# The queries' inverse norms moved from a multiplication onto scale and bias of the exponential, with new tables of order

## The chip, the cores and the metric

The kernel runs on one Trainium2 chip, as one program on all 8 cores. Each core computes one sequence of the batch on its own; the cores exchange nothing. The time of a run is the device time of its slowest core, in microseconds (us). The engines are named as in the profile: PE is TensorE (matrix products, PEld its weight loads), DVE is VectorE, ACT is ScalarE, POOL is GpSimd, and SP is the engine that here only issues DMA transfers.

## The reference, cut to what matters

Two layers on a sequence of 512 tokens of width 128. The first (local attention with 16 heads and a latent branch, a mixture of 8 experts, a linear recurrence) is not changed. The second has a feed-forward place that holds two small transformer layers of its own; the change lies in their attention:

```python
q = l2norm(q) * qs                     # 8 heads of 64
k = l2norm(k) * ksc
q, k = rotary_xpos(q, k)
bq = q.reshape(b, h, w, 64, d) * 8.0   # windows of 64 tokens
sim = einsum('bhwid,bhwjd->bhwij', bq, bk)   # keys of the window and of the one before it
sim = where(mask, -max, sim)
attn = softmax(sim, axis=-1)
out = einsum('bhwij,bhwjd->bhwid', attn, bv)
```

`l2norm(t)` is `t / max(|t|, 1e-12)`. The norm of a query is one number for each token and head. It can be multiplied onto the query, or onto that query's row of scores.

## The kernel before, in words

Each core keeps its sequence as 4 tiles of 128 tokens. After the first layer and the recurrence the two small layers run as four **parts** j = 0 to 3: part j is layer j // 2 on half j % 2 of the tokens (256 tokens, 2 tiles, 4 windows). One part goes through these steps:

- `h_made`, `qk`, `v`: PE makes queries and keys in four **units** u (even: queries of a tile, odd: its keys), each 128 x 512, and the values.
- ACT squares each unit (`square`, L984). DVE's `parts` (L1935, L1937, L1940) makes the two products of the rotation and sums the squares by head into `ss`. POOL adds the two products (`rotated`, L773) into `qr`.
- DVE's `root_step` (L1953 to L1971) turns a tile's 16 sums into 16 inverse norms `inv` in 11 small dependent instructions.
- POOL multiplies the queries by `inv` (`scaled_queries`, L781), DVE the keys (`scaled_keys`, L1980). Both need the 11th root step.
- PE turns queries and keys (L1506); ACT copies the turned queries into a block-diagonal tile `q_bd` (L1001) and the keys into `room` (L997).
- For each of 4 windows: PE makes scores for 4 pairs of heads (L1369 adds the mask, L1372), DVE takes the negated maximum (L1989), ACT takes four exponentials with their sums (L1012), DVE the reciprocal (L1996), POOL multiplies the probabilities (`weights`, L789), PE turns them (L1385), ACT copies (L1021), PE multiplies by the values (L1407), DVE copies out (L2004).
- `wo` (L1422), `y_mid` (L2027), a shift (L1430, L1432), a layer norm (L1861 to L1872 on DVE, L753 on POOL), `f_made` (L1441), ACT's `f_cols` (L1031), `ga` (L1449, L1455), ACT's Gelu (L1040), DVE's `mlp` (L2050), `w2` (L1464), `y_out` (L2058), which starts the part two later.

In a score tile a partition holds one head of a pair and one query of the window: partition 64a + q is head 2n + a, query q. In `inv` the partition is the token. So an inverse norm lies on another partition than its row of scores.

Nothing decides the order at run time but semaphores. Each engine walks through numbered steps, and the tables `POOL_AT`, `ACT_AT`, `PE_AT` and `DVE_AT` say at which step of that engine each piece stands; an engine whose next instruction waits holds up all behind it. Two further tables, `ZEROS_IN_PAIR` and `ZEROS_IN_LAYER`, say how many products of zeros (L1091, 128 x 512, results thrown away) PE does ahead of a pair of the first attention or of a place in a part. Exp and Gelu need different tables in ACT; a table is loaded by itself ahead of a function that lacks it, and small activations on `table_of` (L1055, L1057) can be placed to load one early.

The function loaded with Exp in the windows reads

```python
last = A.activation(probs[...], ps[...], ACT.Exp,
                    bias=wmax[:, w % 4, n:n + 1], accum_out=wmax[:, w % 4, 4 + n:5 + n])
```

## Time and profile before

| | |
|---|---|
| median of 2 runs | 273.55 us (273.44 to 273.65) |
| the profiled execution | 273.29 us, slowest core's span 271.5 us |
| spans of the 8 cores | 262.1 to 271.5 us |
| mean granted PE clock of the cores | 0.918 to 0.974 of full speed |
| busy: PE, DVE, ACT, POOL | 92%, 69%, 57%, 56% |
| by time: loads and first attention | 0 to about 75 us |
| experts, with the recurrence at their end | about 75 to 170 us |
| the four parts | about 137 to 270 us |

The profile shows one core, the slowest, in one execution. Busy time is a share of the whole span; the stages have different limits, so each stage is read from its own stretch: which instruction waited last, and for whom. The granted clock is a share of 2.4 GHz, and in this trace it is 1.0 or 0.5 at any moment; a mean between them says for how long which held. Times in a timeline count from the start of the core's own span.

### The profile page before, as it was taken

How to read it: one execution, taken by the hardware profiler on the slowest of the kernel's cores; microseconds unless marked ns; L12 is line 12 of the kernel's file. 1: busy time of each engine (PE TensorE's matmuls, PEld its weight loads, DVE VectorE, ACT ScalarE, POOL GpSimd, SP SyncE). 2: the span in 40 equal slices, each digit the busy share in tenths (PEclk: the TensorE clock that was granted, in tenths of full speed). 3: DMA queues.
4: the chain of work that ended last, by engine and by line, in shares of the span. 5: the costliest groups of instructions: out<-in, count | busy, mean ns of one | idle time of the engine just before them, and what ended most of it. 6: DMA issues, size and time to landing. Idle time of an engine off the chain costs nothing.

```text
span 271.5 us, 5359 instructions; the slowest of 8 cores (262.1 to 271.5 us)
## 1 busy us (share of the span) xinstructions
PE 250.3 (92%) x1770; PEld 189.3 (70%) x1770; DVE 187.3 (69%) x562; ACT 155.3 (57%) x453; POOL 151.2 (56%) x209
## 2 busy tenths in 40 slices
PE   6788999999999999999999998897989999888787
PEld 2545686767678789888866896554567876358675
DVE  2798957266776576576689675699998644985443
ACT  3675555542657445444553787273796783348635
POOL 3769843382549576776846865262656450617440
PEclk9999555555799999999999999999999999999999
DMA  5999910000000000000000100002110000030000
GB/s 139 308 332 341 344 64 2 0 0 2 0 4 1 2 0 0 2 0 4 1 0 1 39 2 2 1 0 53 27 40 2 0 4 0 0 77 4 19 2 21
DMA packets 3531, 12.51 MB, mean 46 GB/s; under 512 B 432, under 2 KB 1712, under 8 KB 2864
## 3 DMA queue, kind: packets, MB, share of 16 engines
q1 hardware_dynamic: 3360, 12.04, 14.4%
q8 instruction: 14, 0.23, 0.3%
q10 hardware_dynamic: 144, 0.13, 0.2%
q14 instruction: 13, 0.11, 0.1%
HBM read 10.33 MB, written 0.26 MB: 39 GB/s over the span
## 4 chain that ended last, share of the span: by engine, by line
PE 57%; DVE 18%; issue 8%; ACT 7%; POOL 6%; DMA 3%; SPq 0%; ACTq 0%; DVEq 0%; POOLq 0%
PE ps L1217 6%; PE ps L1204 6%; PE ps L1205 6%; PE ps L1111 4%; PE ps L1128 4%; DVE rope_b L1937 3%; DVE rope_a L1935 3%; PE ps L1372 3%; DVE ss L1940 3%; PE ps L1091 3%; DMA pack_attention<-in_attention 3%; ACT rings L1012 3%; PE ps L1142 2%; PE ps L1506 2%; PE ps L1422 2%
## 5 line engine op out<-in xcount | busy, mean ns | idle before, releaser
L741 POOL TENSOR_TENSOR low<-low,wqk 128x256 f32<-128x256 f32 (+1 forms) x48 | 35.0, 739 | 23.3 <-PE ps L1217 12.7
L917 ACT ACTIVATE low<-ps 128x256 f32<-128x256 f32 (+1 forms) x48 | 18.5, 386 | 32.1 <-PE ps L1205 24.3
L659 POOL TENSOR_TENSOR rings<-rings,pack_attention 128x512 f32<-128x512 f32 x16 | 20.9, 1305 | 22.1 <-ACT rings L882 21.9
L1759 DVE SCALAR_TENSOR_TENSOR low<-low,ps 128x256 f32<-128x256 f32 (+1 forms) x48 | 19.9, 417 | 19.1 <-ACT wqk L918 19.0
L1204 PE MATMUL ps<-xt,gate_w 128*128 128x256 f32 (+1 forms) x96 | 29.4, 387 | 0.7 <-DVE low L1759 0.7
L773 POOL TENSOR_TENSOR qr<-rope_a,rope_b 128x512 f32<-128x512 f32 x16 | 20.2, 1270 | 16.8 <-DVE ss L1940 16.7
L873 ACT ACTIVATE rings<-ps,maxes 128x128 f32<-128x128 f32 x64 | 19.6, 369 | 16.8 <-DVE maxes L1633 16.8
L1217 PEld LDWEIGHTS ps<-down_w,low 128*128 128x128 f32 (+1 forms) x192 | 26.4, 191 | 3.5 <-issue 1.2
L1205 PE MATMUL ps<-xt,up_w 128*128 128x256 f32 (+1 forms) x96 | 28.6, 379 | 0.0
L1217 PE MATMUL ps<-down_w,low 128*128 128x128 f32 (+1 forms) x192 | 27.6, 276 | 0.1
L789 POOL TENSOR_TENSOR rings<-rings,wmax 128x512 f32<-128x512 f32 x16 | 16.9, 1062 | 14.2 <-DVE wmax L1996 14.1
L1012 ACT ACTIVATE rings<-ps,wmax 128x128 f32<-128x128 f32 x64 | 22.8, 379 | 1.3 <-DVE wmax L1989 1.1
L1091 PE MATMUL ps<-any_col,zero_row 128*128 128x512 bf16 x56 | 19.1, 444 | 4.0 <-POOL any_col L632 2.2
L1205 PEld LDWEIGHTS ps<-xt,up_w 128*128 128x128 f32 (+1 forms) x96 | 17.4, 181 | 3.4
L1625 DVE COPY_PREDICATED ps<-pack_attention,ps 128x256 f32<-128x256 int32 x24 | 10.0, 424 | 13.0 <-PE ps L1116 12.8
L1495 PE MATMUL ps<-pack_layer,ht 128*128 128x512 f32 x32 | 16.8, 613 | 1.1 <-ACT ht L968 1.1
L918 ACT COPY wqk<-ps 128x256 f32<-128x256 f32 (+1 forms) x48 | 17.7, 369 | 0.0
L1372 PEld LDWEIGHTS ps<-room,q_bd 128*128 128x128 f32 x128 | 16.8, 192 | 0.9 <-issue 0.3
L1204 PEld LDWEIGHTS ps<-xt,gate_w 128*128 128x128 f32 (+1 forms) x96 | 14.9, 182 | 3.4 <-DVE low L1759 1.8
L984 ACT ACTIVATE room<-ps 128x512 f32<-128x512 f32 x16 | 9.6, 597 | 12.9 <-PE ps L1495 12.9
L781 POOL TENSOR_TENSOR qr<-qr,inv 128x512 f32<-128x512 f32 x8 | 8.7, 1090 | 14.8 <-DVE inv L1971 13.8
L1372 PE MATMUL ps<-room,q_bd 128*128 128x128 f32 x128 | 16.9, 275 | 0.0
(267 smaller groups left out, 609.9 us busy)
## 6 DMA issues: line engine op xcount, KB each, us to landing
pack_layer<-in_layer SPq DMA_DIRECT2D x2, 1557.0 KB, 28.5
down_w<-in_down_w SPq DMA_DIRECT2D x1, 1536.0 KB, 20.3
vte<-vt SPq DMA_DIRECT2D x12, 128.0 KB, 2.3
gate_w<-in_gate_w SPq DMA_DIRECT2D x1, 1408.0 KB, 12.3
up_w<-in_up_w SPq DMA_DIRECT2D x1, 1408.0 KB, 16.1
pack_rear<-in_rear SPq DMA_DIRECT2D x1, 840.0 KB, 21.3
pack_attention<-in_attention SPq DMA_DIRECT2D x1, 690.0 KB, 7.4
qr<-in_rope SPq DMA_DIRECT2D x1, 512.0 KB, 22.6
```

The costliest lines, as they stand in the source:

```text
L659: G.tensor_tensor(p_cur[:, q % 2], pt[:, q % 2], key_before[:].unsqueeze(1).to_broadcast([P, 4, P]), ALU.mult).then_inc(a_cur, 1)
L741: G.tensor_tensor(hid[0:n, k % 2, :], sil[0:n, k % 2, :], up[0:n, k % 2, :], ALU.mult).then_inc(m_hid, 1)
L773: G.tensor_tensor(qr[:, u, :], rope_a[u % 2][:], rope_b[u % 2][:], ALU.add).then_inc(d["rot"], 1)
L873: last = A.activation(prob[:, q % 2, first + a], ps[:, pair_bank(p), a * 2 * P + P:(a + 1) * 2 * P], ACT.Exp, bias=maxes[:, p % 4, a:a + 1])
L917: A.activation(sil[0:n, k % 2, :], ps[0:n, k % 2, 0:TH], ACT.Tanh, scale=0.5)
L1012: last = A.activation(probs[:, w % 4, n * P:(n + 1) * P], ps[:, bank(j, i % 2), n * P:(n + 1) * P], ACT.Exp, bias=wmax[:, w % 4, n:n + 1], ...
L1091: T.matmul(ps[:, bank_, :], zero_row[:], any_col[:].to_broadcast([P, S]), start=True, stop=True)
L1204: T.matmul(ps[0:n, k % 2, 0:TH], gate_w[:, lo:lo + n], xt_h, start=True, stop=True)
L1205: T.matmul(ps[0:n, k % 2, TH:2 * TH], up_w[:, lo:lo + n], xt_h, start=True, stop=True).then_inc(m_made, 1)
L1217: last = T.matmul(ps[:, 2 + ge % 2, i * P:(i + 1) * P], hid[0:n, k % 2, i * P:(i + 1) * P], down_w[0:n, c, :], start=(c % 3 == 0 and i == ...
L1372: last = T.matmul(ps[:, bank_, n * P:(n + 1) * P], q_bd[:, n, w].rearrange("p h q -> p (h q)"), kt[:, n, first:first + P], start=False, st ...
L1759: V.scalar_tensor_tensor(sil[0:n, k % 2, :], sil[0:n, k % 2, :], 1.0, ps[0:n, k % 2, 0:TH], ALU.add, ALU.mult).then_inc(m_silu, 1)
```

## The change

What it does:

- `scaled_queries` is gone from POOL. The turned queries are the rotated ones without their norm; PE waits for `rot` in place of `q_scaled`.
- SP copies the inverse norms of the queries to the partitions of the score tile: four transfers for each tile of tokens (`query_scales`), each of 64 partitions by 4 numbers, so 32 transfers in all. They stand in SP's queue behind the value transfers of their part.
- For that, DVE writes the sums of the queries' squares in another order of heads.
- DVE has a new small instruction for each window (`window_bias`, 16 in all): the negated maximum times the scale, 128 x 4. The first for each tile also waits for the four transfers.
- Each of the 64 exponentials takes a scale by partition in addition to its bias.
- The working tile of the root steps is halved (`nw`, used by parts in turn).
- All four tables of order and both tables of zeros are new, in the first attention and the experts too.

```diff
-ZEROS_IN_PAIR = [2, 0, 1, 3, 0, 0, 3, 0, 0, 0, 0, 1, 0, 0, 0, 0, 0, 0, 0, 0, 0, 1, 0, 1, 0, 0, 0, 0, 0, 0, 0, 0]
-ZEROS_IN_LAYER = [[0, 0, 0, 0, 1, 0, 2, 3], [1, 0, 0, 1, 3, 1, 0, 0], [1, 0, 0, 0, 0, 3, 0, 1], [3, 3, 0, 0, 3, 3, 1, 3]]
+ZEROS_IN_PAIR = [3, 2, 2, 1, 2, 0, 1, 1, 0, 1, 3, 0, 0, 0, 0, 0, 0, 0, 0, 0, 0, 0, 0, 0, 0, 0, 0, 0, 0, 0, 0, 0]
+ZEROS_IN_LAYER = [[0, 0, 2, 0, 1, 1, 1, 0], [0, 1, 2, 0, 1, 1, 0, 1], [1, 0, 0, 0, 2, 0, 1, 2], [3, 1, 1, 3, 0, 0, 0, 3]]
...
-    "rope": [35, 47, 57, 73],
+    "rope": [17, 37, 47, 71],
...
-    "q_scaled": [[89, 91], [108, 109], [115, 119], [131, 132]],
...
-        nw = sb("nw", [P, 4, TT, 2, 16])
+        nw = sb("nw", [P, 2, TT, 2, 16])
-        wmax = sb("wmax", [P, 4, 3 * NP])
+        wmax = sb("wmax", [P, 4, 4 * NP])
+        spread_scale = sb("spread_scale", [P, 4, WH, NP])
+        def q_scale(j, i):
+            return spread_scale[:, j, i, :]
...
+            def query_scales(j, t):
+                sp.wait_ge(d["root"], at(j, "root", ROOT_STEPS * (t + 1)))
+                for q in range(2):
+                    for a in range(2):
+                        src = inv[W * q:W * q + W, j, 16 * t + NP * a:16 * t + NP * a + NP]
+                        sp.dma_start(spread_scale[W * a:W * a + W, j, 2 * t + q, :], src)\
+                            .then_inc(scale_spread[2 * (j % 2) + t], 16)
             for j in range(4):
                 even_values(j)
+                for t in range(TT):
+                    query_scales(j, t)
...
-            def scaled_queries(j, t):
-                u = 2 * t
-                pool.wait_ge(d["root"], at(j, "root", ROOT_STEPS * (t + 1)))
-                pool.wait_ge(d["rot"], at(j, "rot", u + 1))
-                q = qr[:, u, :].rearrange("p (h k) -> p h k", h=8)
-                G.tensor_tensor(q, q, inv[:, j, 8 * u:8 * u + 8].unsqueeze(2).to_broadcast([P, 8, W]),
-                                ALU.mult).then_inc(d["q_scaled"], 1)
...
-                act.wait_ge(d["maxed"], at(j, "maxed", i + 1))
+                act.wait_ge(d["scaled"], at(j, "scaled", i + 1))
...
-                                        bias=wmax[:, w % 4, n:n + 1], accum_out=wmax[:, w % 4, 4 + n:5 + n])
+                                        scale=q_scale(j, i)[:, n:n + 1], bias=wmax[:, w % 4, 12 + n:13 + n],
+                                        accum_out=wmax[:, w % 4, 4 + n:5 + n])
...
-                    name = "k_scaled" if u % 2 else "q_scaled"
-                    pe.wait_ge(d[name], at(j, name, u // 2 + 1))
+                    if u % 2:
+                        pe.wait_ge(d["k_scaled"], at(j, "k_scaled", u // 2 + 1))
+                    else:
+                        pe.wait_ge(d["rot"], at(j, "rot", u + 1))
...
-                last = V.tensor_reduce(ss[:, j, 8 * u:8 * u + 8], h8(squares[u % 2]), AX_X, ALU.add)
-                last.then_inc(d["parts"], 1)
+                sums_ = ss[:, j, 8 * u:8 * u + 8]
+                if i == 0:
+                    sums_ = sums_.rearrange("p (a n) -> p n a", a=2)
+                    by_head_ = squares[u % 2].rearrange("p (n a k) -> p n a k", n=NP, a=2)
+                else:
+                    by_head_ = h8(squares[u % 2])
+                V.tensor_reduce(sums_, by_head_, AX_X, ALU.add).then_inc(d["parts"], 1)
...
+            def window_bias(j, i):
+                w = WH * (j % 2) + i
+                dve.wait_ge(d["maxed"], at(j, "maxed", i + 1))
+                if i % 2 == 0:
+                    dve.wait_ge(scale_spread[2 * (j % 2) + i // 2], 64 * (j // 2 + 1))
+                V.tensor_tensor(wmax[:, w % 4, 12:16], wmax[:, w % 4, 0:4], q_scale(j, i),
+                                ALU.mult).then_inc(d["scaled"], 1)
```

**Place 1: PE in the first attention.** From the product that makes the latent queries (L1266) on: L1091 are the zeros, L1111 the scores of a pair of heads, L1128 the turning of probabilities, L1272 the latent scores. Before:

```order
L1266 MATMUL ps<-xt,pack_attention 32x512
L1091 MATMUL ps<-any_col,zero_row 128x512 x3
L1111 MATMUL ps<-qk 128x128 x2
L1272 MATMUL ps<-rk_bd,vte 128x256 x4
L1111 MATMUL ps<-qk 128x128 x2
L1128 MATMUL ps<-pack_first,rings 128x128 x4
L1111 MATMUL ps<-qk 128x128 x2
L1128 MATMUL ps<-pack_first,rings 128x128 x4
L1091 MATMUL ps<-any_col,zero_row 128x512 x3
```

And now (the same operations are L1098, L1118, L1135 and L1279):

```order
L1273 MATMUL ps<-xt,pack_attention 32x512
L1098 MATMUL ps<-any_col,zero_row 128x512 x2
L1118 MATMUL ps<-qk 128x128 x2
L1098 MATMUL ps<-any_col,zero_row 128x512
L1118 MATMUL ps<-qk 128x128 x2
L1135 MATMUL ps<-pack_first,rings 128x128 x4
L1098 MATMUL ps<-any_col,zero_row 128x512 x2
L1118 MATMUL ps<-qk 128x128 x2
L1279 MATMUL ps<-rk_bd,vte 128x256 x4
L1118 MATMUL ps<-qk 128x128 x2
L1098 MATMUL ps<-any_col,zero_row 128x512
L1118 MATMUL ps<-qk 128x128 x2
```

The zeros, two runs of three before, are spread in ones and twos between the pairs, and the first turning stands ahead of the latent scores.

**Place 2: ACT at the end of part 2's windows.** `rings,wmax` is a window's exponentials, `up_w` is `f_cols`, `gate_w` the Gelu of part 1. Before:

```order
L1012 ACTIVATE rings,wmax<-ps,wmax 128x128 x4
L1031 ACTIVATE up_w<-ps,pack_rear 128x256
L1012 ACTIVATE rings,wmax<-ps,wmax 128x128 x4
L1021 COPY room<-ps 128x512
L1040 ACT_TABLE_LOAD
L1040 ACTIVATE gate_w<-ps,pack_rear 128x256 x2
L1040 ACTIVATE gate_w<-ps,pack_rear 85x256
L1021 COPY room<-ps 128x512
```

And now:

```order
L1018 ACTIVATE rings,wmax<-ps,wmax,spread_scale 128x128 x4
L1038 ACTIVATE up_w<-ps,pack_rear 128x256
L1028 COPY room<-ps 128x512
L1047 ACT_TABLE_LOAD
L1047 ACTIVATE gate_w<-ps,pack_rear 128x256 x2
L1047 ACTIVATE gate_w<-ps,pack_rear 85x256
L1062 ACTIVATE table_of<-eps 128x1 x2
L1018 ACT_TABLE_LOAD
L1018 ACTIVATE rings,wmax<-ps,wmax,spread_scale 128x128 x4
```

The last window's exponentials stand behind the Gelu, with a load of the Exp table between. In part 3 it is alike: before, the Gelu of part 2 stands ahead of all four windows; now it stands between the first and the second, again with a load on each side.

**Place 3: DVE between the third unit of part 3 and its keys.** Before:

```order
L2027 TENSOR_TENSOR down_w<-y,ps 128x256
L1935 TENSOR_TENSOR rope_a<-ps,rope_c 128x512
L1937 TENSOR_TENSOR rope_b<-ps,rope_s 128x512
L1940 TENSOR_REDUCE ss<-room 128x8
L1953 TENSOR_SCALAR ss<-ss 128x16
L1861 BN_STATS stats_r<-down_w 128x6
L1861 BN_STATS stats_r<-ps 128x6
L1861 BN_STATS stats_r<-down_w 128x6
L1861 BN_STATS stats_r<-ps 128x6
L1864 BN_AGGR mv_r<-stats_r 128x2 x2
L1935 TENSOR_TENSOR rope_a<-ps,rope_c 128x512
```

And now (the unit is L1944, L1946, L1955, the root steps L1967 to L1985, `y_mid` is L2050, the keys L1994, the layer norm L1870):

```order
L1944 TENSOR_TENSOR rope_a<-ps,rope_c 128x512
L1946 TENSOR_TENSOR rope_b<-ps,rope_s 128x512
L1955 TENSOR_REDUCE ss<-room 128x8
L1981 SCALAR_TENSOR_TENSOR inv<-nw,inv 128x16
L2050 TENSOR_TENSOR down_w<-y,ps 128x256
L1973 TENSOR_TENSOR nw<-inv 128x16
L1983 SCALAR_TENSOR_TENSOR nw<-nw,ss 128x16
L1985 SCALAR_TENSOR_TENSOR inv<-nw,inv 128x16
L1994 TENSOR_TENSOR qr<-qr,inv 128x512
L1870 BN_STATS stats_r<-down_w 128x6
```

The statistics of part 2's layer norm, and its four normalising instructions behind them, stood between the units; now they stand behind part 3's first keys.

## Rows read from the trace of the kernel before

**Rows 1.** Page of the slowest core: busy time, clock by slices, loads.

```profile
PE 250.3 (92%) x1770; PEld 189.3 (70%) x1770; DVE 187.3 (69%) x562; ACT 155.3 (57%) x453; POOL 151.2 (56%) x209
...
PEclk9999555555799999999999999999999999999999
...
pack_layer<-in_layer SPq DMA_DIRECT2D x2, 1557.0 KB, 28.5
```

**Rows 2.** Spans and mean granted clock of cores.

```profile
core 1: 270.7 us, clock 0.937
core 2: 262.1 us, clock 0.974
core 3: 271.5 us, clock 0.918
```

**Rows 3.** Core 2, 50 to 70 us: busy PE, PEld, DVE, ACT, POOL; clock.

```profile
50.00:70.00 20.00, 18.06 (x205) 13.63 (x207) 17.20 (x53) 12.80 (x39) 12.54 (x12) 1.00 0.01 2
```

**Rows 4.** The same stretch of core 3, the slowest.

```profile
50.00:70.00 20.00, 20.00 (x147) 14.64 (x139) 11.15 (x30) 7.94 (x24) 9.73 (x8) 0.50 0.00 1
```

**Rows 5.** Timeline of PE, core 3: start, us, line, tiles, idle before.

```profile
27.77 1.09 PE L1128 MATMUL ps<-pack_first,rings 128*128 128x128 f32 x4 [1.32 <-ACT rings L882]
...
36.59 3.43 PE L1287 MATMUL ps<-rv_bd,vt 128*128 128x16 f32 x16
```

**Rows 6.** Groups by line from 150 us: busy, mean ns, idle before.

```profile
L1012 ACT ACTIVATE rings<-ps,wmax 128x128 f32<-128x128 f32 x64 | 22.8, 379 | 1.3 <-DVE wmax L1989 1.1
...
L781 POOL TENSOR_TENSOR qr<-qr,inv 128x512 f32<-128x512 f32 x8 | 8.7, 1090 | 14.8 <-DVE inv L1971 13.8 <-DVE ss L1953 0.9
```

**Rows 7.** Groups of ACT, forms apart: line 1031, scale and bias by partition.

```profile
L1031 ACT ACTIVATE up_w<-ps,pack_rear 128x128 f32<-128x128 f32 x2 | 0.9, 458 | 4.4 <-PE ps L1441 4.4
```

**Rows 8.** Timeline of ACT: a table load and the three gelus of a half.

```profile
220.29 1.28 ACT L1040 ACT_TABLE_LOAD   x1
...
240.71 1.33 ACT L1040 ACTIVATE gate_w<-ps,pack_rear 128x256 f32<-128x256 f32 x3 [1.22 <-PE ps L1449]
```

**Rows 9.** Line 612 of SP's queue: issue times and landing.

```profile
L612 SPq DMA_DIRECT2D vte<-vt x6: 576/582/583, 152.2 to 239.3; - x6
...
DMA to landing us min/median/max: 2.3/2.3/2.4
```

**Rows 10.** Timeline of DVE: start, us, line, tiles.

```profile
206.66 1.19 DVE L1967 SCALAR_TENSOR_TENSOR inv<-nw,inv 128x16 f32<-128x16 f32 x1
...
228.93 0.68 DVE L1935 TENSOR_TENSOR rope_a<-ps,rope_c 128x512 f32<-128x512 f32 x1
...
230.72 0.68 DVE L1935 TENSOR_TENSOR rope_a<-ps,rope_c 128x512 f32<-128x512 f32 x1
...
240.18 0.18 DVE L1971 SCALAR_TENSOR_TENSOR inv<-nw,inv 128x16 f32<-128x16 f32 x1
240.46 1.56 DVE L1980 TENSOR_TENSOR qr<-qr,inv 128x512 f32<-128x512 f32 x1
```

**Rows 11.** Timeline of POOL beside it.

```profile
206.55 1.26 POOL L773 TENSOR_TENSOR qr<-rope_a,rope_b 128x512 f32<-128x512 f32 x1
...
240.44 1.04 POOL L781 TENSOR_TENSOR qr<-qr,inv 128x512 f32<-128x512 f32 x1 [3.37 <-DVE inv L1971]
```

**Rows 12.** Chain that ended last: start, us, what.

```profile
162.12 1.41 ACT rings L1012 x8
...
164.11 1.31 ACT rings L1012 x7
...
202.26 1.04 POOL qr L781
...
218.30 0.97 ACT rings L1012 x5
...
246.78 1.50 ACT rings L1012 x8
...
256.35 1.05 POOL rings L789
```

More of the change, by code:

```diff
@@ L83 @@
     "scale0": [1],
[L84 to L91 removed]
+    "turn": [3, 4, 5, 8, 9, 10, 11, 13, 16],
@@ L96 @@
[L96 to L102 removed]
+    "skip": [[73], [99]],
+    "y_dev": [[76], [100]],
+    "rot": [[82, 84, 85, 90], [102, 104, 105, 106], [107, 108, 113, 114], [121, 122, 123, 126]],
@@ L239 @@
+    "bias": [[209, 212, 218, 222], [271, 279, 288, 294], [302, 310, 321, 327], [359, 367, 373, 376]],
+    "s_centre": [148],
 }
@@ L2061, in layer @@
                     window_max(j, i)
+                for i in placed(s, DVE_AT["bias"][j]):
+                    window_bias(j, i)
                 for i in placed(s, DVE_AT["sums"][j]):
```

258 lines of the change are left out of this document (126 added, 132 removed), and 20 rows, old and new, of tables (ACT_AT, DVE_AT).

## The prediction, written before the changed kernel ran

> **What bounds the kernel now.** I read the spans of the cores first, then the clock, then the chain of waits, then each engine's timeline at the places where the chain changes engine.
>
> The page shows PE busy 92% of the span, and a clock that stands at half speed in seven and a half of the 40 slices, about 27 to 73 us, with full speed before and after [rows 1]. The cores run the same program, but their spans run from 262.1 to 271.5 us, in the order of their clocks [rows 2]. Where that comes from is one stretch: between 50 and 70 us core 2 has clock 1.00 and PE busy 18.1 of 20 us with 205 products, core 3 has clock 0.50 and PE busy all 20 us with 147 [rows 3, 4]. So on the slowest cores **PE at half clock bounds the first attention**, on the fastest DVE and its neighbours do (DVE 17.2 of 20 us against 11.2). The metric is the slowest core: what helps only a core that kept its clock is worth nothing. The clock fell on core 3 while PE did latent scores and waited 1.3 us for a copy of ACT [rows 5].
>
> From about 75 to 160 us PE is busy throughout in the experts. Behind that come the four parts, where the chain of waits goes from engine to engine: exponentials at 162 and 164 us, POOL's multiplication of queries at 202 us, exponentials at 218 us, DVE's units from 229 us, exponentials at 247 us, POOL's last `weights` at 256 us [rows 12]. There no engine is full; latency in a row of dependent steps counts, and the change works on it.
>
> **The change part by part.** Terms are summed against the profiled execution, 273.3 us (span 271.5 and 1.8 around it), which lies 0.3 under the median of the runs.
>
> *Zeros and the order ahead of 75 us.* The tables hold 56 products of zeros before (11, 12 and 33) and 55 after (11, 16 and 28): nothing. New is that some stand in the stretch in which the clock fell, and that the 1.3 us gap of PE gets work [rows 5]. If the clock falls some us later, what is that worth? Core 1 kept a mean clock of 0.937 against 0.918 and was 0.8 us shorter [rows 2]: the first half of the half-clock time costs little, since PE isn't the bound there. I take **-0.8**; ends 0 and -9.4 (core 2 against core 3), the far end being a rival below. I take the near end since the long run of sixteen products with 16 columns [rows 5] is still there, now with two groups of values behind it instead of zeros.
> One cost I set at nothing: POOL's first rope table now stands ahead of the third `weights` of the first attention, and waits for the layer weights, which land 28.5 us after their issue at about 7 us [rows 1], so at 36 us. Its cover is PE, which now has that third group behind the sixteen small products that end at 40.0 us [rows 5]. Without the cover it would cost up to 2 us.
>
> *The exponentials.* They get a second operand by partition. The trace has no such exponential. An ACTIVATE with scale and bias by partition takes 458 ns for 128x128 [rows 7], one with a bias alone 379 ns [rows 6]: +0.08 us each, 0.32 for a window, 5.1 for all 64. Ends: 0 (all beside other work) and 5.1 (all on the chain). I charge the windows that stand on the chain. Two in part 0 [rows 12]: **+0.6**.
>
> *Parts 1 and 2, from the first units of part 1 to the start of part 3's (228.9 us).* Gains: one window of part 2, 1.5 us, was on the chain ahead of the table load and the Gelu [rows 8, 12] and now stands behind them, -1.5. POOL's multiplication at 202.3 us, 1.0 us on the chain [rows 12], is gone, and ACT's two copies of those queries, 1.2 us ahead of the keys' copy, can be done while DVE still works at the root: -2.2. Costs: ACT is busy without a gap in part 1's windows, so their scales count in full, 4 x 0.32 = 1.3; a load of the Exp table, 1.28 us [rows 8], which lay in a gap of ACT, now stands directly ahead of part 1's first exponentials, +1.3. Sum **-1.1**. Ends: -3.7 (costs hidden) and +2.6 (gains hidden).
>
> *Part 3.* Three pieces. (a) DVE from its first unit at 228.9 us to the end of the first root at 240.4 takes 11.4 us [rows 10]. A unit is 1.8 us (start to start), four are 7.2; ten root steps in a row are about 2.1 and `y_mid` 0.4; the other 1.7 are statistics and normalising, which now come behind the keys, while two window copies and one maximum's worth of waiting, 0.7, come in: -1.0. (b) From the end of that root to the first exponentials at 246.8 us it is 6.4 us [rows 10, 12]. In it the keys' multiplication took 1.56 us, beside POOL's of 1.04 [rows 10, 11]; it falls to about 0.7. The queries are copied ahead, and `ga` stands behind the first scores. But the scales must come: four transfers, issued 0.58 us apart, 2.3 us to landing [rows 9], so 1.7 + 2.3 = 4.0 us, then 0.2 for `window_bias`. I expect the keys' way (0.7, turning 0.5, copy 0.6, scores 1.3, maximum 0.7) to be 3.8 us and the transfers to end last: 4.3, so -2.1. (c) The windows: from 246.8 us to the last `weights` at 256.4 they take 9.6 us [rows 12]. On ACT it is now four windows of 1.5 + 0.32, a load of each table 2.6, the Gelus 1.33 [rows 8], two copies 1.2, and 0.2 for the reciprocal: 12.6, so +3.0. Sum **-0.1**, ends -3.1 and +3.0. A transfer as small as these (64 rows of 16 bytes) isn't in the trace; the nearest is the 128 KB one of rows 9, and I take its time for issue and landing.
>
> By the Trainium skill (DMA: Bandwidth & Descriptors, Specifications) a transfer needs 512 bytes for line rate, and below that goes by read-modify-write. By the rows above, (b) stands as it is, since only 1 KB is moved; by the rule it would be longer, and part of the fourth rival.
>
> *DVE and POOL.* A root step of 0.17 us took 1.19 while POOL ran a sum of 1.26 [rows 10, 11]: a small DVE instruction with both inputs in SBUF waits until POOL is done. Removing 8.7 us of POOL's multiplications [rows 6] takes such waits away (the one of 0.9 us on the chain is in (b)); the 16 new `window_bias` are instructions of the kind that waits, and `weights` of the window before often runs then. Ends: 0 and 16 x 1.0 = 16. POOL is busy 56% of the time [rows 1], by my estimate a third of that in such operations when a maximum ends, so one in five, with 0.5 us left on average; for six windows on the chain that is 6 x 0.2 x 0.5 = 0.6, of which a little goes beside other waits: **+0.5**. The Trainium skill says this as a rule against the change (SBUF — State Buffer, SBUF: two separate sides): the pair of ports is an exclusive lock for the whole instruction. With every one of the 16 meeting a full lock the sum would be 16 us higher.
>
> *Nothing:* the reordered sums (same 128x512), the halved `nw` (DVE alone uses it, in order), one ACT table load more in all. The 32 issues on SP hold up only the value transfers of the next part, which are needed first by that part's windows.
>
> Sum: -0.8 + 0.6 - 1.1 - 0.1 + 0.5 = **-0.9**, 272.4 us for this execution, **272.5** for a median.
>
> **The rivals.**
> 1. *The clock holds, or comes back early, on all eight cores* (22%). The zeros now lie in ones and twos through the stretch where it fell, and core 2 shows that the same later work keeps full clock once it has it. Against it: core 3 kept half speed until about 70 us, and core 1 with a clock of 0.937 must have had it for most of that time too [rows 2], the sixteen small products remain, and no zeros follow them; all eight cores must manage. Core 2's span instead of core 3's, -9.4 in place of -0.8: 263.9; if the clock returns only at about 50 us, the stretch behind it gains what core 2 shows: 147 of 205 products in 20 us is a loss of 5.7 us [rows 3, 4], so 266.8.
> 2. *The gains are taken up* (18%): POOL's multiplication was mostly beside other work (it waited 14.8 us for DVE itself [rows 6]), and scales, loads and port waits count more than charged. All of 5.1 on the chain where I charge 0.6 + 1.3 + 1.3, and port waits of 1.5: +2.9, 275.4.
> 3. *Not what it says*: the norm is off the chain but only the new order moves the time. That would lie inside my range and changes no chance.
> 4. *The scales come late* (8%), and the time is over the one before. DVE waits in order for the four transfers, and behind it stand root steps, maxima and keys of the next tile. In parts 2 and 3 the way by the keys has under 0.5 us to spare in the first window. With a landing of 2.3 + x us each of four such places costs about x; from x = 0.3 on it eats the gain of 0.9, and with x = 2 it gives 272.4 + 8 = 280.
>
> **Numbers.** Forecast 52%, rivals as given. Two per cent, about 5.5 us, is what a measurement of this kernel can tell from no change. Faster by more (under 268.1): rival 1, 22%. Slower by more (over 279.0): rival 4, 8%. Within: 70%. The range reaches over the bounds of the unknown costs and to the middle of rival 1, leaving out its better half and rival 4: 264.5 to 277.
>
> **What will show it.** In the new profile: the clock by slice on all cores (term 1); exponentials of about 460 ns (else 380); the start of part 3's first unit relative to the end of the experts (-1.1); from there 10.4 us to its first root, 4.3 us to its first exponentials, 12.6 us to the last `weights`; `window_bias` at 0.17 us where POOL rests and up to 1.2 where it runs; and who releases it: a transfer in the first window of parts 2 and 3, the maximum otherwise. A slowest core without a half-clock stretch after 50 us would make the forecast wrong, as would a landing over 3 us.

## The result: 11 us slower, outside the range

The changed kernel took 284.71 us (281.19 to 285.24, median of 11 runs), the kernel before 273.55 beside it (10 runs): a ratio of 1.0396, 95% interval 1.0347 to 1.0445. Forecast was 272.5, range 264.5 to 277, with 8% on slower. The profiled execution took 281.9 us. Executions in which one die ran over 1% longer than the other at a lower clock are left out of the ratios, which leaves new_way_old_order, idle_transfers and before_fewer_pair_zeros one or two executions each, so these have a median here and no ratio.

Page of the changed kernel (its slowest core), answering [rows 1, 6]: busy time; clock by slice; the chain by engine; the exponentials and the zeros; the new transfers:

```profile
PE 248.2 (89%) x1769; PEld 188.2 (67%) x1769; DVE 192.9 (69%) x578; ACT 161.3 (58%) x454; POOL 142.4 (51%) x201
...
PEclk9889855559979999999999999999999999999999
...
PE 44%; DVE 21%; ACT 18%; issue 9%; DMA 3%; POOL 2%; SPq 1%; ACTq 0%; DVEq 0%; POOLq 0%
...
L1018 ACT ACTIVATE rings<-ps,wmax,spread_scale 128x128 f32<-128x128 f32 x64 | 28.7, 468 | 4.6 <-DVE wmax L2012 4.5
...
L1098 PE MATMUL ps<-any_col,zero_row 128*128 128x512 bf16 x55 | 18.1, 431 | 2.3 <-POOL any_col L649 2.2
...
spread_scale<-inv SPq DMA_DIRECT2D x32, 1.0 KB, 1.8
```

The exponentials take 468 ns and not 379, ACT holds 18% of the chain, POOL is busy 142.4 us and not 151.2. Spans and mean clock of its cores, answering [rows 2]:

```profile
core 0: 278.5 us, clock 0.939
...
core 3: 274.4 us, clock 0.956
core 4: 273.2 us, clock 0.956
core 5: 280.1 us, clock 0.933
```

The clock is 1.0 or 0.5 at any moment, so a mean of 0.937 over 270.7 us says that the core spent 34 us at half. Two cores with nearly the same mean spent equally long at half, and can be laid side by side; below this is called "at equal clock". Before's core 1 (0.937) took 270.7 us, core 0 of the changed kernel (0.939) 278.5, 7.8 more. Over all runs of this study the median span of cores with a clock of 0.936 to 0.940 is 270.4 us before (76 cores) and 278.2 after (46); at 0.953 to 0.958 it is 265.7 (25) and 273.4 (25). So **some 7.7 us are lost at equal clock**; on cores with a long half-clock stretch (0.915 to 0.922) it is 10.7 (272.1 and 282.8, 20 and 4 cores). The slowest core, which sets the time, is such a one: the median of its clock over the runs was 0.925 before and 0.9125 after.

| From | to | before, core 1 | after, core 0 | difference |
|---|---|---|---|---|
| start | part 0 (its shift matmul) | 133.5 | 135.8 | +2.3 |
| there | part 1 | 38.6 | 39.8 | +1.2 |
| there | DVE's first unit of part 3 | 56.0 | 56.8 | +0.8 |
| there | end of its first root | 11.4 | 10.7 | -0.7 |
| there | its first exponentials | 6.4 | 5.6 | -0.8 |
| there | its last `weights` | 9.6 | 12.7 | +3.1 |
| there | end | 15.2 | 17.1 | +1.9 |

Starts are read from the timelines of PE, DVE, ACT and POOL. Between before's core 4 and after's core 4 (0.955 and 0.956) the same differences stand within 0.2, but for the first, 1.7. From the start of part 0 on the granted clock is full nearly throughout, and the cores agree: all eight of before's trace take 137.1 or 137.2 us from there to their end, and seven of the eight of the changed kernel 142.7 or 142.8 (the eighth, core 2, whose clock falls once more at 168 us, 144.2). So 5.6 us are lost behind the start of part 0, whatever the clock ahead of it did. What is lost ahead of it is less sure: among the four cores of the changed kernel at 0.939 the start of part 0 scatters from 135.2 to 136.2.

### The profile page after: what moved, and what is told of

It reads as the page before. It is cut to its first block, busy times and chain, and to the rows that moved or that the text cites. A ratio compares the mean times of both kernels' runs of the same rounds, so it can differ in the third digit from the quotient of the medians.

```text
span 280.1 us, 5398 instructions; the slowest of 8 cores (273.2 to 280.1 us)
## 1 busy us (share of the span) xinstructions
PE 248.2 (89%) x1769; PEld 188.2 (67%) x1769; DVE 192.9 (69%) x578; ACT 161.3 (58%) x454; POOL 142.4 (51%) x201
## 3 DMA queue, kind: packets, MB, share of 16 engines
q1 hardware_dynamic: 5920, 12.08, 14.2%
## 4 chain that ended last, share of the span: by engine, by line
PE 44%; DVE 21%; ACT 18%; issue 9%; DMA 3%; POOL 2%; SPq 1%; ACTq 0%; DVEq 0%; POOLq 0%
ACT rings L1018 8%; PE ps L1211 5%; PE ps L1212 5%; PE ps L1224 5%; PE ps L1118 3%; PE ps L1135 3%; PE ps L1098 2%; DVE rope_b L1946 2%; DVE ss L1955 2%; PE ps L1247 2%; DMA x_in<-in_x 2%; DVE rope_a L1944 2%; ACT room L1028 2%; PE ps L1471 1%; PE ps L1149 1%
## 5 line engine op out<-in xcount | busy, mean ns | idle before, releaser
L758 POOL TENSOR_TENSOR low<-low,wqk 128x256 f32<-128x256 f32 (+1 forms) x48 | 34.4, 728 | 31.1 <-PE ps L1224 17.0
L797 POOL TENSOR_TENSOR rings<-rings,wmax 128x512 f32<-128x512 f32 x16 | 17.6, 1098 | 34.3 <-DVE wmax L2019 34.2
L676 POOL TENSOR_TENSOR rings<-rings,pack_attention 128x512 f32<-128x512 f32 x16 | 21.5, 1349 | 19.7 <-ACT rings L888 19.7
L1018 ACT ACTIVATE rings<-ps,wmax,spread_scale 128x128 f32<-128x128 f32 x64 | 28.7, 468 | 4.6 <-DVE wmax L2012 4.5
L1212 PE MATMUL ps<-xt,up_w 128*128 128x256 f32 (+1 forms) x96 | 29.5, 389 | 0.0
L790 POOL TENSOR_TENSOR qr<-rope_a,rope_b 128x512 f32<-128x512 f32 x16 | 20.3, 1271 | 17.1 <-DVE ss L1955 17.1
L1224 PEld LDWEIGHTS ps<-down_w,low 128*128 128x128 f32 (+1 forms) x192 | 25.5, 191 | 2.7 <-issue 1.2
L1224 PE MATMUL ps<-down_w,low 128*128 128x128 f32 (+1 forms) x192 | 26.8, 276 | 0.0
L1098 PE MATMUL ps<-any_col,zero_row 128*128 128x512 bf16 x55 | 18.1, 431 | 2.3 <-POOL any_col L649 2.2
L1118 PE MATMUL ps<-qk 32*128 32x256 f32 (+1 forms) x64 | 15.7, 398 | 1.1 <-ACT rings L879 1.1
L1118 PEld LDWEIGHTS ps<-qk 32*128 32x128 f32 x64 | 10.0, 246 | 9.6 <-issue 9.3
```

Source lines behind the costliest of these rows:

```text
L676: G.tensor_tensor(p_cur[:, q % 2], pt[:, q % 2], key_before[:].unsqueeze(1).to_broadcast([P, 4, P]), ALU.mult).then_inc(a_cur, 1)
L758: G.tensor_tensor(hid[0:n, k % 2, :], sil[0:n, k % 2, :], up[0:n, k % 2, :], ALU.mult).then_inc(m_hid, 1)
L790: G.tensor_tensor(qr[:, u, :], rope_a[u % 2][:], rope_b[u % 2][:], ALU.add).then_inc(d["rot"], 1)
L1018: last = A.activation(probs[:, w % 4, n * P:(n + 1) * P], ps[:, bank(j, i % 2), n * P:(n + 1) * P], ACT.Exp, scale=q_scale(j, i)[:, n:n + ...
L1098: T.matmul(ps[:, bank_, :], zero_row[:], any_col[:].to_broadcast([P, S]), start=True, stop=True)
L1118: last = T.matmul(both[:, a, (0 if qb else P):2 * P], qk[slot, u, qb * P:(qb + 1) * P].bitcast(F32R), qk[slot, u + 2, first:(qb + 1) * P]. ...
```

## Experiments

Theory: the new way of the norm costs more than charged, because each longer exponential, each hop to `window_bias` and each port wait lies on the chain. First rival: the new order costs. Second: the clock of the slowest core. "Front" below is all that stands ahead of part 0, the first attention and most of the experts.

**Way and order apart.** `new_way_old_order` has the diff's functions and before's tables (zeros too):

```
 POOL_AT: "q_scaled" taken out
 DVE_AT: "bias" (j, i) right behind "max" (j, i), all else in before's order
```

> Scale and bias as in the change, all four orders and the zeros as in the kernel before (each window_bias right behind its maximum; the queries' multiplication gone from POOL). Theory 'the new way costs': the windows that stand on the chain in the old order (2 + 4 + 3 + 4 of 16) each lose 0.32 us by longer exponentials and 0.2 by window_bias, 6.8 us, less 1.0 for POOL's multiplication and 1 for port waits: 4.8 over the kernel before, about 278.4. Theory 'the new order costs': the way alone is worth at most +2, about 275.5, and the other 9 of the 11 us belong to the order.

283.86 us (282.21 to 285.99, 5 runs; before 273.62). Not 278 and not 275: the way alone is 10 us slower. At equal clock it is 8.2 (0.966 to 0.971: 271.9 against 263.7) or 8.6 (0.936 to 0.940: 279.0 against 270.4), with four cores of the new kernel in each. The fourth cell, the old way in the new order, wasn't tried: there PE turns queries of the second tile ahead of the first tile's scores, and the multiplication of these queries needs a root that DVE finishes behind the maximum of those scores.

The two halves of the order, with the new way:

```
front_of_before: first attention and experts (items and zeros) in before's order, parts in the new one
front_of_after:  the other way round
```

> The change, but first attention and experts (with their zeros) in the order of the kernel before; the four parts in the new order. Between cores with equally long half-clock stretches the new kernel had lost 2.3 us by the start of part 0. If that is the order of the front, this gives 2.3 less than the change, about 282.4. If the extra time of the slowest core is the new front too (its clock falls later but on more cores), 3 to 4 less, 281. Theory 'the front matters not' (the loss is made up by waits behind): 284.5.

> Scale and bias as in the change, first attention and experts in the new order, the four parts and their zeros in the old one. If front and rear add: 2.3 over new_way_old_order. It has 2.5 to 5 us less than the change if the new order of the parts is what costs, and nothing less if the way costs alone (then new_way_old_order is near 282 too).

283.12 us (ratio 1.0351, interval 1.0321 to 1.0381) and 290.70 (1.0645, 1.0584 to 1.0706). The second is worse than either whole order. The seam shows why such hybrids tell little: front_of_before spends 43.0 us in part 0 on the five cores whose clock falls once more between 161 and 170 us, and 41.5 on the three others (the whole orders 39.8 and 40.4); front_of_after has 43.0 on all. The parts are interwoven with the end of the experts, and the halves of two orders do not fit there. Cleaner is the table above beside core 7 of new_way_old_order (0.939): start to part 0 132.6, part 0 40.4, on to part 3 59.7, from there to the end 45.5. Against it the new order gains 0.6 in part 0 and 2.9 on the way to part 3, and loses 0.6 from there on and 3.2 ahead of part 0: together a loss of 0.3, which is nothing beside the scatter ahead of part 0.

**The way, in a ladder.** Four kernels in the old order; queries stay without their norm in all four, whose outputs are therefore not the reference's. All four have the change's order of sums, its halved `nw` and PE's wait for `rot`.

```
no_norm:        no multiplication, exp(bias=max)
scale_operand:  + scale=ones[:, n:n + 1] in each exponential
scale_and_bias: + window_bias multiplies by the ones, exponentials wait for it
idle_transfers: + SP issues the 32 transfers, nobody waits
```

> First of a ladder in the old order: the queries' multiplication is gone from POOL and nothing comes in its place (no transfers, no window_bias, exponentials with the maximum as bias as before), so the queries stay without their norm. Its gain is what the change could win in the old order. On the chain POOL's multiplication is 1.0 us in part 1 and about 0.5 ahead of the first windows of the other parts; the port wait of 0.9 in part 3 goes as well. All theories: 1 to 3 us less than the kernel before, 271.5.

> Second step: as no_norm, but each exponential takes a scale by partition, from a tile of ones. Theory 'the longer exponentials are the main cost': 0.36 us for each of some 13 windows on the chain, 4 to 4.7 over no_norm, 276. Theory 'the bias and the transfers are': the exponentials are half hidden, 1 to 2 over no_norm.

> Third step: as scale_operand, and window_bias multiplies each negated maximum by the ones and the exponential waits for it. In the old order with true scales it took 0.16 us in 10 of 16 windows and 0.45 to 0.73 in 6, where POOL was running. With the hop from DVE to itself 0.2 to 0.3 us for each window on the chain: 3 to 4 over scale_operand, 279.5. Rival 'the maximum is hidden behind ACT': 1 over it.

> Fourth step: as scale_and_bias, and SP issues the 32 transfers of the scales, but nobody waits for them or reads them (the scales are still ones). Theory 'the transfers are harmless': the time of scale_and_bias, within 0.5, and then what is left to new_way_old_order (283.9) is the wait for them. Rival 'they hold up the value transfers on SP, or their receipts slow the engines': 1 us or more over scale_and_bias.

| Kernel | median us | spans at clock 0.966 to 0.971 | step | from part 0's start to the end | step |
|---|---|---|---|---|---|
| before | 273.69 | 263.7 (125 cores) | | 137.1 | |
| no_norm | 274.94 | 264.9 (18) | +1.2 | 138.5 | +1.4 |
| scale_operand | 279.21 | 268.5 (10) | +3.6 | 141.9 | +3.4 |
| scale_and_bias | 280.76 | 271.1 (2) | +2.6 | 144.7 | +2.8 |
| idle_transfers | 281.14 | 270.6 (4) | -0.5 | 144.7 | 0 |
| new_way_old_order | 283.86 | 271.9 (4) | +1.3 | 145.6 | +0.9 |

The third column rests on two to four cores in its last rows. The fifth is surer: it is read from the trace, where the cores of one kernel take the same time for each stage within 0.2 us from part 0 on. (It has the cores whose clock stays full from part 0 on. From scale_operand down the clock of some cores falls once more near the end, on core 2 of scale_operand to 0.63 on the mean of 262 to 266 us, and just these cores, four of eight there, take 1.3 us more. new_way_old_order also varies in part 0, by 0.5.) Ratios of the first three to before: 1.0064 (1.0017 to 1.0110), 1.0226 (1.0152 to 1.0300), 1.0294 (1.0222 to 1.0366). The **second operand** costs 3.4 to 3.6 us, about ten windows of 0.36. The **bias** costs 2.6 to 2.8: each window's `window_bias` takes 0.2, and at five of 16 there is a port wait of 0.3 to 0.6 on top; how the cost divides between the two no run separates. In new_way_old_order, core 0, timelines of DVE and of POOL:

```profile
187.68 0.73 DVE L1993 TENSOR_TENSOR wmax<-wmax,spread_scale 128x4 f32<-128x4 f32 x1
...
191.81 0.16 DVE L1993 TENSOR_TENSOR wmax<-wmax,spread_scale 128x4 f32<-128x4 f32 x1
```

```profile
187.13 1.26 POOL L771 TENSOR_TENSOR qr<-rope_a,rope_b 128x512 f32<-128x512 f32 x1 [1.05 <-DVE ss L1936]
```

The issues cost nothing measurable. The wait for true scales costs about 1, of which 0.4 to 1.0 in part 0, whose first `window_bias` starts 1.1 to 1.6 us behind the start of its maximum and not 0.7, and the rest behind the last `weights`. The surprise is the first rung: taking work away made the kernel 1.2 to 1.4 us slower.

**Why less work took longer.** Part 3 of the kernel before, core 3, DVE:

```profile
237.84 0.31 DVE L1872 TENSOR_SCALAR up_w<-down_w,mv_r,rstd_r 128x64 f32<-128x64 f32 x1
...
238.31 0.16 DVE L1955 TENSOR_SCALAR nw<-ss 128x16 int32<-128x16 int32 x1
...
238.72 0.17 DVE L1959 TENSOR_TENSOR nw<-inv 128x16 f32<-128x16 f32 x1
```

The same in no_norm, core 0, DVE and below it POOL:

```profile
230.19 1.00 DVE L1859 TENSOR_SCALAR up_w<-down_w,mv_r,rstd_r 128x64 f32<-128x64 f32 x1
231.11 0.33 DVE L1859 TENSOR_SCALAR up_w<-ps,mv_r,rstd_r 128x64 f32<-128x64 f32 x1
231.36 0.49 DVE L1947 TENSOR_SCALAR nw<-ss 128x16 int32<-128x16 int32 x1
231.89 0.17 DVE L1949 TENSOR_SCALAR inv<-nw 128x16 int32<-128x16 int32 x1
232.10 0.58 DVE L1951 TENSOR_TENSOR nw<-inv 128x16 f32<-128x16 f32 x1
```

```profile
229.87 1.26 POOL L768 TENSOR_TENSOR qr<-rope_a,rope_b 128x512 f32<-128x512 f32 x1 [0.46 <-DVE ss L1933]
231.10 0.72 POOL L786 TENSOR_TENSOR down_w<-down_w,pack_rear 128x256 f32<-128x256 f32 x1
231.90 0.74 POOL L790 TENSOR_TENSOR down_w<-down_w,xr 128x256 f32<-128x256 f32 x1
```

In the kernel before the fourth rotation and the two sums of the bias stood behind the multiplication, which waited for the root: POOL was still while DVE normalised and took its root steps. Without it they run beside them, and 0.31 + 0.16 + 0.17 become 1.00 + 0.49 + 0.58. The test keeps POOL's place and drops only the work:

```
+ def held_for_root(j, t): pool.wait_ge(d["root"], ...)   # where q_scaled stood
```

> As no_norm (old order, queries without their norm), but at the two places of each part where POOL multiplied the queries it now only waits for the root and computes nothing. In no_norm POOL ran its fourth rotation (1.26 us) and the bias (0.72 and 0.74) while DVE was normalising and taking root steps of part 3: three of them took 1.00, 0.49 and 0.58 us instead of 0.30, 0.17 and 0.17, and the first root came 1.7 us later than in the kernel before. Theory 'the multiplication's place in the queue kept POOL off the ports': the root comes as early as before, the keys' multiplication stays at 0.7 us, and the time is 1 to 2 us under no_norm and about 0.5 to 1 under the kernel before, 273. Rival 'no_norm lost its time elsewhere': no_norm's 274.9 or more, since POOL is later.

273.64 us against 273.54 before (0.9970, 0.9938 to 1.0002); at equal clock 263.4 against no_norm's 264.9, and from part 0 to the end 136.9 against 138.5 (before 137.1). From part 3's first unit to the end of its first root it is 11.4 us as in the kernel before, 12.9 in no_norm. So the wait in POOL's queue was a shield: it kept POOL still, and DVE's instructions short, while DVE took its critical steps. To remove the multiplication itself is worth 0.2 to 0.3 us, next to nothing.

**Where the gains of the new order went.** Three edits of the change, each against one suspect:

```
values_later:     ACT's v_rows of part 2 behind part 1's exp 0 and exp 1
no_rear_zeros:    ZEROS_IN_LAYER all 0
late_normalising: part 3's first eight products of zeros taken out; f_xn of part 2 behind part 3's first bias
                  (f_cols behind its first exp, f_made behind its second scores)
```

> The change with two of ACT's copies (the values of part 2) moved behind part 1's first two windows, where the kernel before has them. In the trace of the change the first of them waits for the value transfers of part 1, which land at 194.1 us, and part 1's keys, queries, the table load and the first exponentials (197.3) stand behind it on ACT. Theory 'this wait is the new bound of part 1': 1.4 us less than the change, 283.3. Rival 'something else is late then' (root, keys, the table load): the change's time, within 0.3.

> The change without the 27 products of zeros in the four parts. In the change's trace nine of them (1.96 us) stand between the queries' and the keys' turning of part 3, with the keys ready 0.7 us after the first of them started; three (0.65) stand on the way to part 1's first scores. Theory 'the new place of the zeros ate the early keys': 1.5 to 2.2 us less than the change, 282.3. Rival 'the clock needs them': the granted clock falls in a part, and the time is 1 us or more over the change.

> The change without the eight products of zeros ahead of part 3's turning of keys, and with the normalising of part 2's rows moved behind part 3's first maximum and bias on DVE (its copy on ACT behind the first exponentials, its turning on PE behind the second scores). Without zeros alone the first maximum of part 3 stood at 247.4 us, right behind four normalising instructions, one of them waiting for POOL, while its scores were done at 246.3. Theory 'zeros and normalising each held the first window': from the end of part 3's first root to its first exponentials 4.6 us instead of 5.6, and 1 us less than the change at the end, 283. Rival 'the Gelu is then late by as much': the same start of the exponentials, but no gain at the end. If the clock falls in part 3 without its zeros the time is over the change's.

(The change has 28 products of zeros in the parts and the kernel before 33; the expectations of no_rear_zeros and, below, of before_no_rear_zeros and before_fewer_pair_zeros miscount them, but the edits set the whole table to 0 or leave it.)

Part 3 in the chain of waits of the changed kernel, core 0, and then on DVE's timeline of no_rear_zeros, core 2:

```profile
243.30 1.96 PE ps L1098 x9
245.26 0.87 PE ps L1515 x8
```

```profile
242.96 0.69 DVE L1994 TENSOR_TENSOR qr<-qr,inv 128x512 f32<-128x512 f32 x1
...
245.69 0.63 DVE L1881 TENSOR_SCALAR up_w<-down_w,mv_r,rstd_r 128x64 f32<-128x64 f32 x1 [0.31 <-POOL rstd_r L770]
246.24 0.33 DVE L1881 TENSOR_SCALAR up_w<-ps,mv_r,rstd_r 128x64 f32<-128x64 f32 x1
246.49 0.63 DVE L1881 TENSOR_SCALAR up_w<-down_w,mv_r,rstd_r 128x64 f32<-128x64 f32 x1
247.04 0.33 DVE L1881 TENSOR_SCALAR up_w<-ps,mv_r,rstd_r 128x64 f32<-128x64 f32 x1
247.29 0.68 DVE L2003 TENSOR_REDUCE wmax<-ps 128x4 f32<-128x512 f32 x1
```

Nine products of zeros hold the turning of the keys, which were finished at 243.9, until 245.3. Without them the scores are done at 246.3, and the maximum still starts at 247.3: the normalising of part 2, which the change moved behind the keys, stands ahead of it in DVE's queue and waits for POOL. In late_normalising the maximum starts 3.5 us behind the root and not 4.6, and then (core 0, DVE and POOL):

```profile
241.53 0.69 DVE L1984 TENSOR_REDUCE wmax<-ps 128x4 f32<-128x512 f32 x1 [1.03 <-PE ps L1360]
242.26 1.19 DVE L1993 TENSOR_TENSOR wmax<-wmax,spread_scale 128x4 f32<-128x4 f32 x1
```

```profile
242.17 1.26 POOL L771 TENSOR_TENSOR qr<-rope_a,rope_b 128x512 f32<-128x512 f32 x1
```

`window_bias` meets POOL's rotation and takes 1.19 us for 128 x 4 elements. From root to exponentials it is 5.5 us again. Neither theory nor rival of that expectation named it: a third holder, the port. The windows behind it take 14.2 us and not 12.8, and the stretch to the end 18.3 and not 17.1, so the edit loses 2.6 us in all. Times: 288.70 us for no_rear_zeros (1.0510, 1.0453 to 1.0567), 285.80 for late_normalising (1.0437, 1.0334 to 1.0539). no_rear_zeros pays in the clock as well; on its slowest core (core 1) it falls again behind 160 us:

```profile
PEclk9999555568579999999999997799999999989789
250.00:260.00 10.00, 8.71 (x48) 7.29 (x48) 7.57 (x29) 7.57 (x18) 4.60 (x6) 0.83 0.04 3
```

In the second line the columns behind the length are the busy times of PE, PEld, DVE, ACT and POOL, and then the clock, 0.83.

values_later took 284.37 us (1.0448, 1.0343 to 1.0552). Its rival was right: part 1's first exponentials come 22.9 us behind the part's start, 23.0 in the change. Without the wait for the value transfers ACT waits for PE, where the second of the two turnings stands behind three products of zeros.

rope_later puts POOL's first rope table back among the experts' work:

> The change with POOL's first rope table behind the first attention's weights again, between the experts' fourth and fifth product, as in the kernel before. In the change's trace it delays the third weights from 37.4 to 39.95 us, and PE's long run of sixteen small products starts at 41.7 instead of 36.6. My prediction set this at nothing, since PE had other work. Theory 'the cover holds': 284.0, as the change. Theory 'it is the 0.6 to 2.3 us that the front has lost by the start of part 0': 1 to 2 us less, 282.5.

284.03 us (1.0369, 1.0327 to 1.0411), at equal clock 279.2 against 278.2. Nothing was won, so the cover held, and what the front lost isn't the table.

**The clock of the slowest core.** Four edits of `ZEROS_IN_PAIR` alone:

```
fewer_pair_zeros:        the change, [9] = 1 and [10] = 3 set to 0 (12 left of 16)
no_pair_zeros:           the change, all 0
before_more_pair_zeros:  before, [9] += 1, [10] += 3 (16 of 12)
before_fewer_pair_zeros: before, all 0
```

> The change without four of the 16 products of zeros among the first attention's scores (the one and the three at about 38 us), so that it has 12 as the kernel before. Three of them take 1.4 us on the chain at half clock. Theory 'the additional zeros are what the front lost': part 0 starts 1.4 to 1.9 us earlier on cores of the same clock, 282.5. Rival 'PE has to wait there anyway, or the clock comes back later without them': no gain, 284 to 286.

> The kernel before with the change's four zeros at about 38 us added (one ahead of the tenth and three ahead of the eleventh group of scores; 16 instead of 12). Theory 'these zeros lengthen the half-clock stretch of the slowest core': its mean clock falls from 0.925 to about 0.91 and the median rises by 2 us or more, over 275.5. Rival 'the stretch is longer by the new order of the front, zeros or not': the clock of the slowest core stays at 0.925 and the time within 1 us of the kernel before, 273.5 to 274.5.

> The change without all its 16 products of zeros in the first attention. Theory 'zeros there lengthen the stretch': the slowest core's mean clock stays at 0.935 or more and the time is at most fewer_pair_zeros' 279.6, about 278.5. Rival 'the first twelve keep the clock up for a while': it falls earlier, and the time goes back to 281 or more. At equal clock the span is the change's or up to 1 us less in both.

> The kernel before without its 12 products of zeros in the first attention (the 11 ahead of it and the 28 of the parts stay). Six pieces of zeros, 3.0 us, stand in its chain of waits before 62 us. Theory 'PE bounds there and zeros are only work': 1 to 3 us less than the kernel before, 271.5. Rival 'they keep the clock up for a while': it falls earlier or comes back later, and the time is the same or up to 5 us longer.

| Kernel | us | ratio to before | clock of the slowest core, median over the runs |
|---|---|---|---|
| after | 284.71 | 1.0396 (1.0347 to 1.0445) | 0.9125 |
| fewer_pair_zeros | 279.56 | 1.0205 (1.0126 to 1.0283) | 0.9385 |
| no_pair_zeros | 282.30 | 1.0335 (1.0274 to 1.0395) | 0.9055 |
| before | 273.58 | | 0.925 |
| before_more_pair_zeros | 277.34 | 1.0164 (1.0110 to 1.0218) | 0.919 |
| before_fewer_pair_zeros | 273.45 (267.24 to 275.62) | | 0.918 |

The same four products cost 3.8 us when added to the kernel before and 5.2 in the change (four runs of fewer_pair_zeros; by the intervals of the ratios give or take 1.5 and 2.5). In before_more_pair_zeros their own rows in the half-clock stretch are (PE, core 1):

```profile
35.66 0.61 PE L1091 MATMUL ps<-any_col,zero_row 128*128 128x512 bf16 x1
...
36.96 1.46 PE L1091 MATMUL ps<-any_col,zero_row 128*128 128x512 bf16 x3
```

That is 2.1 us. On cores of clock 0.915 to 0.922 before_more_pair_zeros has 275.3 us against 272.1, and all 3.2 are lost ahead of `mixed`, the end of the first attention (72.5 us on core 6 against 69.3 on before's core 0). On cores of 0.936 to 0.940 the four cost -0.5 in the kernel before and +0.8 (two cores) in the change. So they cost where the half-clock stretch is long, and there about one and a half times their own time; why more than once stays open. Clock by slice of before_more_pair_zeros (core 5), of fewer_pair_zeros (core 6) and of no_pair_zeros (core 3, its slowest):

```profile
PEclk9999555555599999999999999999999999999999
```

```profile
PEclk9979955559889999999999999999999999999999
```

```profile
PEclk9998555577579999999999997999999999999999
```

With the added zeros the clock stands at half for seven slices of 6.9 us; in the change with 12 for four, and parts of others; with none it falls a slice earlier and is partly down until 84 us. At equal clock (0.936 to 0.940) the change without any of these zeros is 3 us shorter (275.2 against 278.2), and only the lower clock of its slowest core (0.9055) takes that back. So in the change 12 are better than 16 and than none. In the kernel before no such best number shows: none and 12 are alike by their medians (273.45 and 273.58), and one of the six runs without took 267.24 us, with all eight cores at 0.955 or above, which no run of the kernel before did.

Last, a try at a kernel faster than both:

> The kernel before without its 28 products of zeros in the four parts. In its chain of waits from 186 us on zeros stand six times, 3.4 us together, two of these (0.9 us at 268.4 and 0.65 at 264.3) in the last 7 us. Theory 'they only delay, and the clock stays up without them': 1.5 to 3 us less than the kernel before, 271.5, and so a kernel faster than both. Rival 'they carry the clock': slower than before, with a granted clock under 1 after 160 us.

273.75 us (0.9987, 0.9958 to 1.0016): no gain. From part 0 on its core 5 (0.937) takes 137.0 us, as with the zeros: they had filled waits, although the chain ran through them. But on six of its eight cores the clock falls once more, and there it is 138.7. Core 0, the clock in one stretch and the six products for the Gelu in it, and the same products on core 0 of the kernel before:

```profile
230.00:240.00 10.00, 7.86 (x41) 6.22 (x40) 6.99 (x26) 5.20 (x10) 4.72 (x5) 0.83 0.18 41
230.88 2.35 PE L1449 MATMUL ps<-up_w,pack_layer 128*128 128x256 f32 x6 [0.66 <-ACT up_w L1031]
```

```profile
239.57 1.56 PE L1449 MATMUL ps<-up_w,pack_layer 128*128 128x256 f32 x6
```

From the first root of part 3 to the first exponentials these six cores take 8.1 us and not 6.4. So the rival was right in part: the zeros carry the clock there on most cores, and the time doesn't show it because those six had short half-clock stretches (0.961 to 0.968) and were not the slowest. No kernel here beats the median of the kernel before.

## Why the prediction was wrong, step by step

The sum was -0.9. At equal clock the table of the result adds up to +7.8: +2.3 ahead of part 0 (charged -0.8), +1.2 in part 0 (+0.6), +0.8 on the way to part 3 (-1.1), +1.6 in part 3 (-0.1, and +0.5 for the ports) and +1.9 behind the last `weights` (no term). The other 3.3 us come with the longer half-clock stretch of the slowest core. (Also, 272.4 for the profiled execution is 272.7 for a median, by the prediction's own 0.3, and not 272.5.)

- *What bounds it*: right. Half clock on the slowest cores to 70 us, latency behind 160.
- *Zeros and the order ahead of 75 us* (-0.8, counted 56 against 55 and called nothing): **wrong, the largest miss at the slowest core.** Only the total was compared, not the place: the first attention got 16 for 12, all of them by about 40 us, at the start of the half-clock stretch or just ahead of it. The four more were worth 3.8 to 5.2 us. The term had no end above nothing, so the range could not hold this. The rope table at nothing, covered by PE: right (rope_later).
- *Order of the front behind it*: not a term at all; the front lost about 2.3 us by the start of part 0 at equal clock, of which fewer_pair_zeros gives 0.4 back (one core each). What in the front's new order costs the rest stays open.
- *Part 0*: +0.6 charged, for two longer windows; measured +1.2. By the ladder the operand costs 1.0 there, the bias 0.7 and the wait for the scales 0.4; the missing multiplication gives 0.3 and the new order 0.6.
- *Exponentials* +0.08 each: right (468 ns predicted 460). Windows on the chain: 2 + 4 + 4 charged, 3.2 us; the ladder has 3.4 to 3.6. The total is right, in part by luck: part 0 has 1.0 for 0.6 charged, and part 3 of the old order 0.9 for 1.3.
- *`window_bias`* at +0.5: **wrong, 2.6 to 2.8 in the old order.** The 0.2 of the instruction itself, for which the exponentials wait in every window, was charged in part 3's first window only. The port waits were the smaller fault: three of 16 were charged, at 0.5 each; the old order has five, of 0.3 to 0.6, and the changed kernel only two (`window_bias` at 0.32 and 0.51 us, else 0.15 to 0.19). The Trainium skill (SBUF — State Buffer, SBUF: two separate sides) calls the port an exclusive lock for a whole instruction; the 1.19 us above agrees, as it ends with POOL's sum. Full locks at all 16 did not come.
- *POOL's multiplication*: its 1.0 of the -2.2, and the wait of 0.9 in part 3: **wrong in its sign** in the old order, +1.2 to +1.4 in all. I credited what the instruction cost and never asked what stood behind it in POOL's queue. The keys' multiplication fell from 1.56 to 0.69 us as forecast, and the root lost more (11.4 to 12.9).
- *Parts 1 and 2* -1.1: measured +1.0 (52.8 and 53.8 us from first unit to first unit). Of the gains of 3.7 there were 2.7, by the comparison with new_way_old_order, which takes 56.5 us from first unit to first unit; the costs were 3.7 (no_norm +0.9, the operand +1.6, the bias +1.2) and not 2.6. The table load ahead of part 1's exponentials was charged 1.3 and ended beside the maximum and the bias (197.3 to 198.6, the bias until 198.4): nearly free.
- *Part 3*: (a) -1.0, measured -0.7; (c) +3.0, measured +3.1; (b) -2.1, measured -0.8. In (a) the normalising was booked as gain because it moved behind the keys, but (b) did not book it as cost, though it now stands ahead of the first maximum. Nine of the zeros I called nothing stand there too. The transfers did not end last.
- *Behind the last `weights`*: no term, +1.9. When the last exponentials end, two turnings and three value products are still to come; before it was one and two.
- *Transfers*: issue 0.60 us, right; landing 1.8 us (1.6 to 3.0) where 2.3 was taken. By the Trainium skill (DMA: Bandwidth & Descriptors, Specifications) pieces under 512 bytes go by read-modify-write. Whether they do here no run tells; the landing is in any case shorter than that of the 128 KB transfers [rows 9], so the longer time that the prediction drew from the rule did not come.

Rival 2 named the mechanism (gains taken up, operands and port waits dearer) with 18% and 275.4; it charged 5.1 + 1.5 and kept the gains of the order. Rival 4 gave slower for another reason, late transfers, which cost about 1 us in the old order, in part 0 and at the end. Rival 3, that only the order moves the time, is turned round: the way alone gives +10 us, and the new order on top of it nothing (front and rear cancel). Rival 1 was looking at the right place with the wrong sign.

## What to carry to other kernels

Before removing an instruction, read what stands behind it in its queue: its wait may keep that engine off a shared port during somebody else's critical steps. Count filler work, such as the products of zeros, by its place and by the clock there, never by total. Book a moved step twice, where it leaves and where it lands, and give every order of a stretch an upper end as well as a lower.

## What the hardware showed

- A DVE instruction of 128 x 4 elements with all operands in SBUF took 0.15 to 0.17 us alone and up to 1.19 beside a POOL sum of 1.26. Removing 8.7 us of POOL work let other POOL work run beside DVE, and three DVE instructions went from 0.64 to 2.07 us together.
- A second operand by partition makes an exponential of 128 x 128 0.09 us longer, in every one of 64.
- A transfer of 1 KB (64 rows of 16 bytes) from SBUF to SBUF is issued in 0.60 us and lands 1.8 us later; 32 of them, waited for by nobody, cost nothing measurable.
- Four products of zeros, 2.1 us by their rows at half clock, moved the slowest core by 3.8 us in one kernel and 5.2 in the other.
- A stretch of 3.4 us at half clock behind the start of part 0 cost a core 1.3 to 1.7 us.
- Without the 33 products of zeros in the parts the clock fell to half for about 3.4 us at 231 to 238 us on six of eight cores of one kernel (granted clock 0.83 from 230 to 240 us on core 0), and six products of 128 x 256 took 2.35 us instead of 1.56.
